# A two-layer decoder on one core: first steps divided anew, gate products on GpSimd, attention norm in two operations

## What was changed

Six of the eight row tiles (`OFFERED`) have both gate products on GpSimd; the last two keep them on VectorE. The first loads are split so that each half of `w_in` counts for its own part, `cT` is computed behind `z` and evacuated behind the first Ln, and the exponential of `a_log` stands behind the evacuation of `dt`. The attention norm's three operations become two, the layer-1 router reads its logits from PSUM, and its three small scalings become one. The orders of all engines and the turn of the banks are new. Cut to its core:

```diff
+OFFERED = range(0, U - 2)
...
     "pe": [
-        "ppp0aaaaaaaaaaaaaass00pppppppssssssssssssssssssa0sas00sps0sppp0000spsppsaaaaaaaaaaaaasss0s0s00s00s00sss00000s0",
...
+        "ppp0ppppss00pppssassaaaaaaaaaaaaassssssssssssss0ss00pss00000sspppsspppssssss00s00sss00000s0000s00000s0s000s000",
+        "00sps0s100s1s11sppps0pspps0000sasssa1111ss00s00000s00s00s00ss00000s1s1s00s0000s11s1s111110sss00011100s1s11ps01",
...
     "dve": [
-        "saa00111pppppaaaaaaaaaaapppssssssssssssssssppppppssa00saaass0s00sss0s0s0ss00ss00s0s00s000ssppppppps000as000a00",
-        "00000assaa0s00000sssa0a00ssa0ss0s0s00ss0010ss00as000aass000ss000s0000000ssss0s000s001asss0100s10ss110sss0s0011",
-        "s0010ssp00ss000ppppppss000aaas0000000000ss0s00000s11ss0s00111s111110s0101111s001ssas00saa0a000001s1s000a0001s0",
-        "00000011ass0s11aa000001s11s0ssa00a111a111110s0s0100s1111001s0s000001s1s0000001s000000011sss011s000001s11s1110s",
-        "00s11111ss0a01s01111s100s1s1s00101100000aaa11a1aa11s111sa11111a000ss1s11111000s10000000s1s1s110s00000s11a1a011",
-        "00a111a011111a0a101111sa00a10000000011111000000000000000001100111000111011111001001111000000000001000111000000",
-        "01101101111111111111111111111111111111111111",
+        "saa0000111pppppppsssssssssssssssspssppppppssaas0s00ssssaassas0s0s0s00ss00a0pss00pppppps000aas000000ass0000000a",
+        "ass0s00000sss0s00s1ssas0s0ssaaa0ss001s0010100s000s11s000ss000s0000000ss11s1ss0s0000011p111s11111ppppppssss0001",
+        "sss0s0s0s001111s100s0s000001ass0001s00010000000as11s0assa0000011as101100ss1110a011111aa0100a1111aa100a000aaa00",
+        "00001s1s1000000000011sass11s1s11s0s00000a111ss011111a00ss0a01ss01111s00ss100a0s000001s1s0001s11000sss0000000a1",
+        "1s10a00000aa11aas011100ss11111a0s010s00ss1111100aaaa0a000001a1a0001000a110000000ssass0s000s0011s1a01100111s111",
+        "11s0s0s0100s00111110s000001s1s0001000s000000011s0aa00000111aaa0110011111111000100a1111000000001000111000110000",
+        "00001110111111111111111111111111111111111111",
     ],
...
     "pool": [
-        "ppppppppppppsaaaaaaaaaaaaaaaaaaaaaaaaaaaaaaaaaaaaaaaaaaaaaaaaaaaaaaaaaaaa0000ssssssssssssss1111sssssssssss000s",
-        "sss00ss000000000000000000000000pssssssppppppsssssss000000ssss000sps00sssss000000000000000000000000ppppppssssss",
...
-    ("pre", 0): ["hid0"], ("pre", 1): ["hid1"], ("pre", 3): ["dt", "bT", "cT"], ("pre", 4): ["z0", "z1"],
+    ("pre", 0): ["hid0"], ("pre", 1): ["hid1"], ("pre", 3): ["dt", "bT"], ("pre", 4): ["z0", "z1", "cT"],
...
-        loads.append((xT[:, 0], d["xT"][:, :, 0:L], 0))
...
-        loads.append((w_in[:, :, 0:E], d["w_in"][:, :, 0:E], 0))
         cw = load("cw", [P, ET, KC], d["cw"], 0)
         cb = load("cb", [P, ET], d["cb"], 0)
-        w_x = load("w_x", [P, ET, TR + 2 * N], d["w_x"], 1)
-        w_dt = load("w_dt", [P, E], d["w_dt"], 1)
-        b_dt = load("b_dt", [P, ET], d["b_dt"], 1)
-        a_log = load("a_log", [P, ET, N], d["a_log"], 1)
-        ident = load("ident", [P, P], d["ident"], 2)
-        skip = load("skip", [P, ET], d["skip"], 2)
-        loads.append((w_in[:, :, E:2 * E], d["w_in"][:, :, E:2 * E], 3))
-        loads.append((ctxT[:, :, :], d["ctxT"].rearrange("c (b l) -> c b l", b=B), 3))
-        loads.append((xT[:, 1], d["xT"][:, :, L:2 * L], 2))
+        loads.append((xT[:, 0], d["xT"][:, :, 0:L], 0))
+        for i in range(2):
+            loads.append((w_in[:, :, i * L:(i + 1) * L], d["w_in"][:, :, i * L:(i + 1) * L], i))
+        w_x = load("w_x", [P, ET, TR + 2 * N], d["w_x"], 2)
+        w_dt = load("w_dt", [P, E], d["w_dt"], 2)
+        b_dt = load("b_dt", [P, ET], d["b_dt"], 2)
+        a_log = load("a_log", [P, ET, N], d["a_log"], 2)
+        ident = load("ident", [P, P], d["ident"], 3)
+        skip = load("skip", [P, ET], d["skip"], 3)
...
+        def gated(n, u):
+
+            if u in OFFERED:
+                return s[f"{n}_offered"], u - OFFERED[0] + 1
+            return s[f"{n}_ready"], u - len(OFFERED) + 1
...
+                if stage == "out" and k == 2 and b in OFFERED:
+                    pool.wait_ge(s["acc_done"], accs[b, N - 1, 0])
+                    pool.wait_ge(*read("gate", b))
+                    gp.tensor_tensor(sg[:, :], acc[:, b % ACC_RING, :], sg[:, :], ALU.mult).then_inc(s["yg_offered"], 1)
+                if stage == "hgrn" and k == 3 and b in OFFERED:
+                    pool.wait_ge(s["o_ready"], b + 1)
+                    gp.tensor_tensor(sgg, o[:, b % 2], sgg, ALU.mult).then_inc(s["q_offered"], 1)
...
-                        pe.wait_ge(loaded[(0, 2, 5)[b]], part_size[(0, 2, 5)[b]])
+                        pe.wait_ge(loaded[(k, 4, 6)[b]], part_size[(k, 4, 6)[b]])
...
-                    t = claim("cT", b)
-                    for lt in range(LT):
-                        last = product(t, lt * N, lambda c: hs[:, p, c, lt * P:(lt + 1) * P],
-                                       lambda c: w_x[:, c, TR + N:TR + 2 * N], ET, N)
-                    fill(last, "cT", b)
...
+                    t = claim("cT", b)
+                    for lt in range(LT):
+                        last = product(t, lt * N, lambda c: hs[:, b % 2, c, lt * P:(lt + 1) * P],
+                                       lambda c: w_x[:, c, TR + N:TR + 2 * N], ET, N)
+                    fill(last, "cT", b)
...
-                    pe.wait_ge(s["yg_ready"], b + 1)
+                    pe.wait_ge(*gated("yg", b))
...
                     A(hs[:, b % 2], du[:, b % 2], ACT.Silu).then_inc(s["hs_ready"], 1)
-                    if b == 0:
-                        act.wait_ge(loaded[1], part_size[1])
-                        A(a_neg[:, :, :], a_log[:, :, :], ACT.Exp).then_inc(s["a_exp"], 1)
                 if stage == "pre" and k == 3:
                     if b:
                         act.wait_ge(*full("z1", b - 1))
                     evacuate("dt", b, dt[:, :], work_bank("dt", b)[:, 0:L])
+                    if b == 0:
+                        act.wait_ge(loaded[2], part_size[2])
+                        A(a_neg[:, :, :], a_log[:, :, :], ACT.Exp).then_inc(s["a_exp"], 1)
                     if b >= 2:
                         act.wait_ge(b_stored[b % 2], 16 * LT * (b // 2))
                     evacuate("bT", b, b_t[:, b % 2, :], work_bank("bT", b)[0:N, 0:L])
-                    if b >= 2:
-                        g = last_group(b - 2)
-                        act.wait_ge(s["acc_done"], accs[g, N - 1, widths[g] - 1])
-                    evacuate("cT", b, c_cols[:, b % 2].rearrange("p t n -> p (t n)"), work_bank("cT", b)[:, 0:LT * N])
...
+                    if k == 5:
+                        if b >= 2:
+                            g = last_group(b - 2)
+                            act.wait_ge(s["acc_done"], accs[g, N - 1, widths[g] - 1])
+                        evacuate("cT", b, c_cols[:, b % 2].rearrange("p t n -> p (t n)"), work_bank("cT", b)[:, 0:LT * N])
...
-                    release(V.tensor_copy(lgs[:, :], work_bank("logit1", u)[:, 0:f.experts + 1]), "logit1", u)
+                    lgs = work_bank("logit1", u)
+                    top = mark(V.max(out=t8[lay][:, :], in_=lgs[:, 0:f.experts]))
+                    V.tensor_copy(dsc[:, 2:3], lgs[:, f.experts:f.experts + 1])
+                    dve.wait_ge(s["dve_link"], top)
+                    V.tensor_tensor(dsc[:, 0:1], t8[lay][:, 0:1], t8[lay][:, 1:2], ALU.subtract)
+                    V.tensor_tensor(dsc[:, 1:2], t8[lay][:, 1:2], t8[lay][:, 0:1], ALU.subtract)\
+                        .then_inc(s["dsc_ready"], 1)
+                    release(V.max_index(out=i8[lay][:, :], in_max=t8[lay][:, :], in_values=lgs[:, 0:f.experts]),
+                            "logit1", u)
                     dve.wait_ge(*read("logit1", u))
-                    link(V.max(out=t8[lay][:, :], in_=lgs[:, 0:f.experts]))
-                    V.tensor_copy(dsc[:, 1:2], lgs[:, f.experts:f.experts + 1])
-                    V.tensor_tensor(dsc[:, 0:1], t8[lay][:, 0:1], t8[lay][:, 1:2], ALU.subtract)\
-                        .then_inc(s["dsc_ready"], 1)
-                    link(V.max_index(out=i8[lay][:, :], in_max=t8[lay][:, :], in_values=lgs[:, 0:f.experts]))
                 elif k == 2:
                     dve.wait_ge(s["ths_ready"], u + 1)
-                    V.tensor_scalar(pr[:, 0:1], ths[:, 0:1], 0.5, 0.5, ALU.mult, ALU.add)
-                    V.tensor_scalar(wf[lay][:, 8:9], ths[:, 1:2], 0.5, 0.5, ALU.mult, ALU.add)
-                    link(V.tensor_scalar(pr[:, 1:2], ths[:, 0:1], -0.5, 0.5, ALU.mult, ALU.add))
+
+                    link(V.tensor_scalar(pr[:, :], ths[:, :], 0.5, 0.5, ALU.mult, ALU.add))
                     route(1, pr)
...
-                            e = f.experts if e is None else e
-                            last = V.scalar_tensor_tensor(out=h, in0=h, scalar=wf[lay][:, e:e + 1], in1=up,
+                            weight = pr[:, 2:3] if e is None else wf[lay][:, e:e + 1]
```

(118 more changed lines are left out.)

15 lines of the change are left out of this document (3 added, 12 removed).

## The computation

```python
x = _layernorm(x + mamba(x))          # 512 channels, 16 states each, scan over 256 steps
x = _layernorm(x + xattn0(x, ctx))    # out = x @ kv; sim = out @ kv.T / 16; layernorm with gamma, beta; softmax
x = _layernorm(x + moe0(x))           # 8 experts of 176, top 2 of softmax, shared 352
x = _layernorm(x + hgrn(x))           # gated linear recurrence over the rows, rms norm, gate, output product
x = _layernorm(x + xattn1(ctx, x))    # sim from ctx, keep the top 76 of 256, sigmoid, symmetrised, mixed with x
x = _layernorm(x + moe1(x))           # 8 experts of 128, softmax over the top 2 logits, gated shared 256
```

## Where the time went without the edit

| what | value |
|---|---|
| time, median of 3 runs | 645.06 us (642.65 to 645.09) |
| profiled execution, its own time | 645.74 us |
| its span | 644.0 us |
| TensorE matmul busy | 541.3 us (84%) |
| VectorE (DVE) busy | 507.4 us (79%) |
| ScalarE (ACT) busy | 432.4 us (67%) |
| GpSimd (POOL) busy | 255.8 us (40%) |
| mean granted TensorE clock | 0.902 |
| chain that ended last | PE 53%, DVE 19%, ACT 10%, issue 8% |

### One profiled run, no edit

How to read it: one execution, slowest core, us unless ns; L and a number is a source line. 1 busy time by engine, 2 the same in 40 slices (tenths; PEclk the granted TensorE clock), 3 DMA queues, 4 the chain that set the end, 5 groups by cost and what they waited for, 6 DMA issues and landing times.

```text
span 644.0 us, 8983 instructions
## 1 busy us (share of the span) xinstructions
PE 541.3 (84%) x2504; PEld 389.1 (60%) x2504; DVE 507.4 (79%) x1169; ACT 432.4 (67%) x964; POOL 255.8 (40%) x406
## 2 busy tenths in 40 slices
PE   3845687989677975799989989997999999999856
PEld 3433465667544653477757576786587676677624
DVE  1399979999997899977999899898998973545332
ACT  2486579699979956896798698877698262262201
POOL 0028856725664664444535444555143010111010
PEclk9685588689969976999989999997999999999959
DMA  8078001373025520470067206500316027133000
GB/s 216 11 248 346 1 3 66 90 227 114 1 70 178 166 66 2 110 237 2 5 173 233 79 2 176 179 3 8 107 49 201 2 76 242 30 101 112 9 2 8
DMA packets 29697, 63.56 MB, mean 99 GB/s; under 512 B 4880, under 2 KB 8208, under 8 KB 29264
## 3 DMA queue, kind: packets, MB, share of 16 engines
q1 hardware_dynamic: 29648, 62.98, 32.1%
HBM read 61.85 MB, written 1.11 MB: 98 GB/s over the span
## 4 chain that ended last, share of the span: by engine, by line
PE 53%; DVE 19%; ACT 10%; issue 8%; POOL 1%; DVEq 0%; POOLq 0%; ACTq 0%
PE work L589 30%; PE work L639 11%; PE h_bank L565 6%; DVE acc L1151 5%; DVE st L1135 4%; PE work L565 4%; ACT dA L928 3%; ACT L928 2%; ACT L800 2%; DVE bst L980 1%; PE h_bank L662 1%; DVE h_tok L1053 1%; DVE row L987 1%; ACT h_tok L800 1%; DVE m L1100 1%
## 5 line engine op out<-in xcount | busy, mean ns | idle before, releaser
L534 POOL TENSOR_TENSOR dbu<-du,b_rows 128x512 f32<-128x512 f32 x128 | 163.2, 1276 | 106.4 <-DVE st L1135 78.5
L928 ACT ACTIVATE dA<-dts,a_neg 128x127 f32<-128x127 f32 x512 | 156.7, 355 | 17.5 <-DVE st L1135 16.9
L1135 DVE TENSOR_TENSOR_SCAN st<-dA,dbu 128x512 f32<-128x512 f32 x128 | 155.7, 1218 | 11.2 <-ACT dA L928 10.6
L565 PE MATMUL h_bank<-ident,st 128*128 128x128 f32 x512 | 93.4, 315 | 47.8 <-DVE st L1135 47.8
L589 PE MATMUL work<-stream,xsT 128*128 128x352 f32 x320 | 113.4, 495 | 7.9 <-ACT h_tok L800 2.8
L565 PEld LDWEIGHTS h_bank<-ident,st 128*128 128x128 f32 x512 | 69.0, 162 | 75.1 <-DVE st L1135 64.9
L1151 DVE SCALAR_TENSOR_TENSOR acc<-h_bank,c_cols,acc 128x512 f32<-128x512 f32 x128 | 93.6, 731 | 15.8 <-PE h_bank L565 15.5
L589 PEld LDWEIGHTS work<-stream,xsT 128*128 128x128 f32 x320 | 60.8, 203 | 39.8 <-issue 5.5
L479 POOL TENSOR_SCALAR var<-mv 128x1 f32<-128x1 f32 x56 | 13.0, 233 | 145.5 <-DVE mv L981 144.9
L800 ACT ACT_TABLE_LOAD x42 | 53.9, 1283 | 7.0 <-PE work L589 6.2
L1053 DVE SCALAR_TENSOR_TENSOR h_tok<-h_tok,wf,work 128x176 f32<-128x176 f32 (+2 forms) x136 | 43.5, 373 | 17.9 <-PE work L589 16.7
(11 more groups left out here) (160 smaller groups left out, 847.9 us busy)
## 6 DMA issues: line engine op xcount, KB each, us to landing
stream<-in_stream SPq DMA_DIRECT2D x80, 352.0 KB, 3.7
stream<-in_stream SPq DMA_DIRECT2D x32, 384.0 KB, 3.5
b_rows<-b_dram SPq DMA_DIRECT2D x32, 256.0 KB, 4.6
stream<-in_stream SPq DMA_DIRECT2D x8, 256.0 KB, 2.8
wg<-in_wg SPq DMA_DIRECT2D x1, 1280.0 KB, 8.5
wu<-in_wu SPq DMA_DIRECT2D x1, 1280.0 KB, 11.1
wd<-in_wd SPq DMA_DIRECT2D x1, 1280.0 KB, 13.7
xT<-in_xT SPq DMA_DIRECT2D x4, 256.0 KB, 4.8
```

Of the source, the lines that this page charges most:

```text
L534: gp.tensor_tensor(tile, du[:, batch % 2, :, lo:hi], b_rows[:, b % 2, k:k + 1, :].to_broadcast([P, ET, P]), ALU.mult).then_inc(s["dbu_read ...
L565: return nc.tensor.transpose(dst, src, ident[:, :])
L928: last = A(dA[i % DA_RING][:, t, 1:P], dts[:, batch % 2, t, lo + 1:hi], ACT.Exp, scale=a_neg[:, t, k:k + 1])
L1135: V.tensor_tensor_scan(st[:, i % ST_RING].rearrange("p t l -> p (t l)"), dA[i % DA_RING].rearrange("p t l -> p (t l)"), dbu[:, i % DBU_RIN ...
```

## On the chip

The edit saved 3.3% of the run time.

The changed kernel took 622.56 us (median of 4 runs, 621.39 to 623.74) against 644.13 us for the kernel before on the same chip: ratio 0.9667, 95% interval 0.9636 to 0.9698. It is 3.3% or 21.6 us faster. The prediction was 637 us with a range from 625 to 649, so the direction was right and the gain almost three times the size forecast.

A forecast was written before the change was run, and what follows sets the result against it. VectorE and TensorE were taken as nearly full through the scans, TensorE alone behind them. VectorE's sum, 13 + 9 - 15 = 7 us less, mostly seen, plus a little better packing, gave 8 us less: 637 us, range 625 to 649.

The forecast's parts named there:

- What bounds the kernel: VectorE and TensorE both nearly full through the scans (73.90 and 76.05 of 80 us from 400), TensorE alone behind the last.
- The better packing: More layer steps before the last scan (257 and 143, from 222 and 123), leaving TensorE less alone: a little gain.
- The start: Before the first scan: skip, kv and gram work put behind, first load halved; du some 9 us earlier, scan near 40.
- The moved selection: First top-k selection, once filling VectorE's wait, now behind the scans of the first two row tiles: costs about 15 us.
- The operations: Gate products, attention norm and router operations taken off VectorE: about 13 us of its work.
- the norms: Eight attention norms on VectorE, each losing one of three operations of about 0.54 us: 4.3 us.
- the gates: Six gate products of 0.77 us and six of 0.43 us moved from VectorE to GpSimd: 7.2 us.
- The router: One copy and two small operations per tile removed from VectorE: by an estimate 2 us in all.
- The rival: GpSimd's in-order gates wait, hold up dbu and stall scans: near 652 us; slower by over 0.5% had chance 0.15.

## Looking back

### Why the prediction was right in direction and wrong in size

The main cause of the measured 21.6 us is not one edit but three, of like size within their errors: a new order of work behind the first scan, an earlier first scan, and cheaper operations on VectorE. With only the new order behind the first scan, the start and all operations as before, the kernel took 636.7 us against 645.1 (ratio 0.9892, 7 us, give or take 2.5). With the new start too it took 629.4 us (0.9795, another 6, give or take 4). With the cheaper operations too, which is the whole change, 622.6 us (0.9667, another 8, give or take 3.5). Putting the start alone back gave 632.7 us (0.978), which gives the start 7 us from the other side.

How the three reach the end is in part argued. The profiles show that TensorE waited less: 17.8 of its 19.8 us less of idle time are waits for VectorE's scans (47.8 us before, 30.0 after), and 7.5 of these are the wait for the first scan. Of the chain of work that ended last TensorE has 53% of 644.0 us and 55% of 620.1 us, about 341 us both times: the other engines' part shrank.

Point by point:

- **What bounds the kernel.** The prediction said that VectorE and TensorE are both nearly full through the scans and that behind the last scan only TensorE is. That was right (behind the last scan TensorE was busy 91.2 of 106.2 us, VectorE 47.3). It then summed VectorE's work one for one, and this is the step that failed. With the start alone put back VectorE was busy the same 500.9 us as in the whole change, and the kernel took 7 to 10 us longer. With the twelve gate products alone put back on VectorE it was busy 5.0 us more, and with the old norm and router 5.6 us more, and the time rose by about 0.5 us each (0.9675 both); only both together cost 7 to 8 us.
- **The better packing, taken as 1 us.** The term most mis-sized. The prediction counted 257 and 143 steps of the two layers before the last scan, where it had been 222 and 123. VectorE's strings have 236 and 127, and had 214 and 105, and no other engine's have those numbers either; the direction of the reading was right. It then booked "a little". Alone it was worth about 7 us, though VectorE was busy 5 us longer in that run (512.7 for 507.4). The stretch behind the last scan shrank from 142.6 to 106.2 us in that run as in the whole change. TensorE's idle time hardly moved in it (102.7 to 101.5 us); its busy time fell from 541.3 to 533.0 us for the same 2504 matmuls, with the mean granted clock at 0.919 for 0.902. That the fuller order earns the clock is argued, not shown, and it isn't all: at equal clock (0.902 and 0.907) the run was still 2 to 5 us faster, and with three gate products badly placed the same orders had a higher clock too (0.911 for 0.903 on average) and weren't faster (648.4 us).
- **The start, taken as 9 us earlier.** The mechanism was right: the skip, kv and gram work put behind, the first load halved. But the first scan came 15.1 us earlier (34.35 for 49.45 us). The chain to du gained 12.8 us, not 9, and a convolution of 2.42 us that stood between du and the first scan was overlooked; the vector order showed it.
- **The moved selection, taken to cost 15 us.** Too much. With nine of its ten rounds left out, 16 us of VectorE work by its durations, the kernel took 615.4 us, 7.4 us less by the ratios (0.9552 against 0.9667; 4 to 11 by the intervals). So VectorE work in its fullest stretch counted about half. Taking it one for one made the prediction book the start as a loss of 6 us, where the start as a whole, selection included, measured a gain of 6 to 7 (15.1 - 7.4 would give 8).
- **The operations, taken as 13 us of VectorE work.** With all of them put back in the new orders VectorE was busy 511.8 us, so 10.9 us more than in the change, and the time rose by 7 to 8 us. In the same orders the norms gave 5.0 us (14.6 to 9.6) where 4.3 were forecast, and the gates 6.6 (9.5 to 2.9) where 7.2 were. The router, taken as 2 us from no row, gave 0.3 us (10.2 to 9.9): its one scaling of three columns takes 344 ns, where each of the three it replaces took some 146.
- **The rival, GpSimd's ordered gates holding up dbu.** It didn't happen. VectorE waited 0.4 us for dbu in the whole span. TensorE waited 2.2 us once for a gate on GpSimd. And the offload was not needed for the gain by itself: with only the gates back on VectorE the kernel took 624.3 us (0.9675).

The range failed because all its terms hung on the one rule that VectorE's work counts one for one. Two terms, the selection and the packing, were wrong in the same direction. That the direction came out is in part luck, since the start was booked as a loss and was a gain.

A GpSimd operation that runs beside a VectorE one can delay it. Against the kernel before, VectorE's busy time fell by 6.5 us only, and not by 10.9, because in the new orders the same old operations took longer: 511.8 us for 507.4. The three old norm operations took 14.5 us for 12.0, and the 48 row scalings of the layer norms 30.6 for 28.3. Durations of the two new norm operations in the kernel after (ns: shortest, median, longest):

```profile
L1191 DVE SCALAR_TENSOR_TENSOR r<-work,mv,lng x8: 473/475/483, 101.0 to 537.9; 128x256 f32<-128x256 f32 x8
L1195 DVE SCALAR_TENSOR_TENSOR r<-r,rstd,lnb x8: 484/620/1407, 101.5 to 538.9; 128x256 f32<-128x256 f32 x8
```

The first reads one input from PSUM and always takes about 475 ns, five times of eight with a 128x512 TENSOR_TENSOR of GpSimd beside it. The second reads both from SBUF. The four that took 754 to 1407 ns began while such an operation ran on GpSimd; of the four that took 484 to 486 ns three had none beside them, and the fourth began 0.14 us before one ended. The longest took 923 ns more than the shortest, less than one dbu product on GpSimd (1274 ns). The Trainium skill, "SBUF — State Buffer", section "SBUF: two separate sides", says that VectorE operations with two SBUF inputs and GpSimd operations that read SBUF share a port pair, which the one that starts first holds for its whole length. These two rows agree with it: only the form with two SBUF inputs is spread, and by less than one GpSimd operation.

### What to carry to other kernels

When two engines are both near full, don't sum the work of one of them one for one. Ask of each moved piece whether it lets the engine that is alone at the end start earlier or wait less, and look at the clock it gets; work in the other engine's full stretch cost about half its length here (7.4 us for 16), and 5 us of it put back cost next to nothing in each of two cases, though both together cost 7 to 8 us. Count how much of the last engine's work an order places before the point where it would be left alone: the new order was worth about as much as all cheaper operations together. On an engine that works in order, where a step stands can outweigh what it costs: moving three gate products of 0.7 us changed the time by 8 to 10 us (639.1 to 629.4, by ratios 0.992 to 0.9795), so an experiment that puts work back must find a good place for it before its time is believed.

### What the runs showed of the hardware

- The time of one and the same kernel goes with the granted TensorE clock from execution to execution. The kernel before took 649.7 us at a mean clock of 0.892 and 641.9 us at 0.907; the run with the operations put back and the gates badly placed took 644.75 us at 0.901 and 636.2 us at 0.919. One hundredth of the mean clock went with about 5 us, which is near 1% of TensorE's 540 us of busy time.
- The state scan (VectorE, 128x512, dA from PSUM and dbu from SBUF) showed nothing of GpSimd's work beside it: 1197 to 1228 ns in all 128 of the kernel after. The smaller scan of hgrn (128x128), which reads both inputs from SBUF, took 391 to 1517 ns in the kernel before, with a median of 412, in the eight that start from zero, and 456 to 484 ns in the eight that take up a carried value.
